# The gate's bias in the threshold layers: written by ScalarE into the projection's tile, in place of two bias matmuls

### What is the reference?

```python
h = jnp.einsum('bnd,ade->bane', feat_in, W)
th = jnp.tanh(h)
attn_src = jnp.einsum('bane,aeo->bano', th, w_src)
attn_dst = jnp.einsum('bane,aeo->bano', th, w_dst)
attn = attn_src + jnp.swapaxes(attn_dst, 2, 3)
attn = jnp.where(attn >= 0, attn, LEAKY_ALPHA * attn)
attn = jnp.where(~adj[:, None, :, :], jnp.float32(-999.0), attn)
attn = jax.nn.softmax(attn, axis=-1)
feat_out = jnp.einsum('banm,bame->bane', attn, h) + b
feat_out = jax.nn.elu(feat_out after the heads are joined)
gate = jax.nn.sigmoid(feat_in @ H_w.T + H_b)
return gate * feat_out + (1.0 - gate) * feat_in
```

### Which lines change?

In the threshold layers the tenth matmul of each gate tile is gone. ScalarE writes the bias row, scaled by 64 and the same on every partition, into both tiles in one instruction (`seed_gate`), right behind `keep_h`, once that has ended. The gate's first product waits for this write and adds to what it finds (`start=False`). The bias is loaded once for all three layers in f32, by three more small transfers in the kernel's opening.

```diff
@@ opening
-        N_CONSTANTS = 6
+        N_CONSTANTS = 9
...
+                for i, layer in enumerate(GATS):
+                    src = a[f"L{layer}_gnn_H_b"].rearrange("(o c) -> o c", o=1).to_broadcast([P, C])
+                    sp.dma_start(gate_bias[:, i, :], src).then_inc(small_loaded, 16)
@@ TensorE, gate_part(g, t, k)
-                        pe.wait_ge(h_sb_ready.sem, h_sb_ready.at(g))
-                    project_part(slot_of[g.layer, H], x_hi[:, g.p], x_lo[:, g.p], t, k, True)
-                    if k == KC - 1:
-                        add_bias(ps_h[:, t, 0:C], g.layer, 1).then_inc(gate_ps_ready.sem, 1)
+                        pe.wait_ge(gate_seeded.sem, gate_seeded.at(g))
+                    slot, last = slot_of[g.layer, H], k == KC - 1
+                    for x, w in ((x_hi, w_hi), (x_hi, w_lo), (x_lo, w_hi)):
+                        ins = nc.tensor.matmul(ps_h[:, t, 0:C], x[:, g.p, k, t * P:(t + 1) * P], w[:, slot, k, :],
+                                               start=False, stop=last and x is x_lo, skip_group_check=True)
+                    if last:
+                        ins.then_inc(gate_ps_ready.sem, 1)
@@ ScalarE
+                def seed_gate(g):
+                    act.wait_ge(h_sb_ready.sem, h_sb_ready.at(g))
+                    row = gate_bias[:, GATS.index(g.layer), :].rearrange("p (o c) -> p o c", o=1).to_broadcast([P, NT, C])
+                    nc.scalar.activation(ps_h[:, :, 0:C], row, ACT.Copy, scale=WSCALE).then_inc(gate_seeded.sem, 1)
@@ ScalarE, in gat_step, first and att_to_gat
                         keep_h(n)
+                        seed_gate(n)
```

More of the change, by code:

```diff
@@ L159, in residual_graph_layers @@
         pick_row = sb("pick_row", [P, 2, P], f16)
+        gate_bias = sb("gate_bias", [P, 3, C])
         bias_col = sb("bias_col", [P, 2, KC])
@@ L364, in residual_graph_layers @@
         vals_ready = Signal(sem("vals_ready"), B, GATS)
+        gate_seeded = Signal(sem("gate_seeded"), B, GATS)
         gate_ps_ready = Signal(sem("gate_ps_ready"), B, GATS, NT)
@@ L1286, in first @@
                         keep_h(g)
+                        seed_gate(g)
                         keep_sd_hi(g)
```

### Where does the old version spend its time?

The page is one execution under the profiler, slowest core; times in us unless marked ns, Lnnn a source line. Parts: engine busy times, 40 slices in busy tenths (PEclk is TensorE's granted clock), DMA queues, the critical chain, the costliest instruction groups (busy, mean ns, idle before and its releaser), DMA issues.

```text
span 2436.0 us, 73012 instructions
## 1 busy us (share of the span) xinstructions
PE 2311.1 (95%) x26624; PEld 1815.5 (75%) x26624; DVE 2117.6 (87%) x4620; ACT 1467.8 (60%) x2603; POOL 1373.4 (56%) x1329
## 2 busy tenths in 40 slices
PE   5899999996999999999997989999999999999995
PEld 4677877875777777777775768778787787787784
DVE  4899999997777777778776799999999999999997
ACT  3566666664566666666665456666666666666663
POOL 2566767775333333333332367777676676777776
PEclk9999999998999999999998999999999999999997
DMA  1222222222221111112111222222222222222221
GB/s 63 96 64 82 75 70 83 75 70 76 62 63 49 54 61 60 50 54 61 54 54 43 64 65 82 81 70 76 82 72 74 84 76 70 83 75 70 83 78 52
DMA packets 149890, 167.76 MB, mean 69 GB/s; under 512 B 45222, under 2 KB 149808, under 8 KB 149808
## 3 DMA queue, kind: packets, MB, share of 16 engines
q1 hardware_dynamic: 114992, 158.25, 20.6%
q10 hardware_dynamic: 34816, 8.40, 1.5%
HBM read 115.09 MB, written 50.33 MB: 68 GB/s over the span
## 4 chain that ended last, share of the span: by engine, by line
PE 60%; DVE 10%; issue 4%; ACT 1%; POOL 1%; DVEq 0%; ACTq 0%; POOLq 0%
PE ps_o L779 7%; PE ps_b L755 7%; PE ps_h L261 6%; PE ps_h L262 6%; PE ps_h L263 6%; PE ps_t L277 5%; PE ps_o L770 4%; PE ps_t L715 4%; PE ps_b L908 3%; PE ps_b L897 2%; PE ps_h L857 2%; PE ps_h L255 2%; PE ps_o L920 2%; DVE masked L1491 2%; DVE stats L285 1%
## 5 line engine op out<-in xcount | busy, mean ns | idle before, releaser
L1391 DVE SCALAR_TENSOR_TENSOR buf_a<-ps_b,mask 128x512 f16<-128x512 f32 x1152 | 766.1, 683 | 52.5 <-PE ps_b L755 44.6
L779 PEld LDWEIGHTS ps_o<-buf_b,buf_a 128*128 128x128 f16 x9216 | 415.5, 98 | 85.9 <-DVE buf_a L1391 3.7
L779 PE MATMUL ps_o<-buf_b,buf_a 128*128 128x66 f16 x9216 | 452.5, 193 | 3.1 <-DVE buf_a L1391 3.1
L261 PE MATMUL ps_h<-w_hi,x_hi 128*128 128x384 f16 x1338 | 439.5, 328 | 10.4 <-DVE x_lo L1364 7.5
L755 PE MATMUL ps_b<-s_parts,pick 128*128 128x256 f16 x2304 | 441.9, 274 | 3.2 <-DVE buf_a L1391 3.1
L262 PE MATMUL ps_h<-w_lo,x_hi 128*128 128x384 f16 x1338 | 439.5, 328 | 0.0
L263 PE MATMUL ps_h<-w_hi,x_lo 128*128 128x384 f16 x1338 | 439.5, 328 | 0.0
L1230 ACT ACTIVATE probs<-masked,neg_max 128x256 f32<-128x256 f32 x384 | 173.2, 501 | 160.3 <-DVE neg_max L1496 158.0
L755 PEld LDWEIGHTS ps_b<-s_parts,pick 128*128 128x128 f16 x2304 | 203.7, 98 | 78.7 <-DVE buf_a L1391 4.1
L1095 ACT ACTIVATE x_hi<-ps_t 128x768 f16<-128x768 f32 x128 | 103.7, 810 | 197.0 <-PE ps_t L277 195.2
L1691 POOL TENSOR_TENSOR buf_b<-buf_g,buf_b 128x792 f16<-128x792 f32 x96 | 157.3, 1639 | 96.2 <-ACT buf_b L1139 96.2
(11 more groups left out here) (127 smaller groups left out, 5633.0 us busy)
## 6 DMA issues: line engine op xcount, KB each, us to landing
x_kept<-x_out SPq DMA_DIRECT2D x96, 384.0 KB, 2.6
x_in<-x_kept SPq DMA_DIRECT2D x96, 384.0 KB, 3.3
x_res<-x_kept SPq DMA_DIRECT2D x96, 384.0 KB, 3.1
x_in<-in_x SPq DMA_DIRECT2D x32, 384.0 KB, 3.4
x_res<-in_x SPq DMA_DIRECT2D x32, 384.0 KB, 3.2
out_x<-x_out SPq DMA_DIRECT2D x32, 384.0 KB, 2.5
mask<-in_adjT ACTq DMA_DIRECT2D x96, 64.0 KB, 1.9
pick<-s_parts SPq DMA_DIRECT2D x192, 6.0 KB
```

The lines of the kernel that those rows point to most:

```text
L261: nc.tensor.matmul(dst, x_part, w_hi[:, w, k, :], start=(k == 0), stop=False)
L779: last = nc.tensor.matmul(sums[:, t, h % HALF].rearrange("p r e -> p (r e)"), w_att[:, h % NW, m, t * P:(t + 1) * P], vals[g.p][:, r, m, h ...
L1391: nc.vector.scalar_tensor_tensor(w_att[:, h % NW], ps_b[:, h % 2, :].rearrange("p (m n) -> p m n", m=NT), 0.0, mask[:, g.p], op0=ALU.is_lt ...
```

### How long did it take before?

| | value |
|---|---|
| measured time | 2434.0 us |
| profiled execution: its own time / span | 2437.81 us / 2436.0 us |
| TensorE (PE) busy | 2311.1 us (95%) |
| VectorE (DVE) busy | 2117.6 us (87%) |
| ScalarE (ACT) busy | 1467.8 us (60%) |
| GpSimd (POOL) busy | 1373.4 us (56%) |
| mean granted TensorE clock | 0.981 of full speed |
| stretch 1700 to 2000 us: PE / DVE / ACT busy | 300.00 / 287.28 / 188.24 us |
| start of `keep_h` in two steps that follow each other | 1910.78 and 1927.32 us |

### What was predicted before the run?

TensorE, never pausing, was taken to set the 16.54 us period. Waits of 0.35 + 0.15 less 0.33 us saved gave +0.17 us a graph, about 16 us over 96, plus perhaps 1 us: 2448 us, 2416 to 2466 (8 in 10).

### What happened to the run time?

Run time went up by 0.87%.

The changed kernel takes 2452.11 us (median of 6 runs, 2451.9 to 2454.97); the kernel before, run beside it, 2433.18 us (2429.28 to 2434.06). The ratio is 1.0087, with a 95% interval of 1.0074 to 1.0099: 18.9 us slower, where 2448 us was forecast.

A forecast was written before the change was run, and what follows sets the result against it.

The forecast's parts named there:

- The saving: On TensorE's path, two bias matmuls a graph go: 0.33 us a graph, about 31 us over 96 graphs.
- The write's own duration: One added ScalarE write of 128x768 between the value copy and the gate's first product: about 0.81 us.
- The first pause: TensorE ahead of the gate's first product, waiting for the bias write: a new pause of about 0.35 us every step.
- The second wait: TensorE ahead of the relative scores, after the delayed score copy and VectorE's steps: about 0.15 us more.
- The sum: Per graph, 0.35 + 0.15 us of TensorE waits less 0.33 us of matmuls: +0.17 us, about 16 us over 96 graphs.
- The way to the other side: ScalarE faster than read, TensorE pausing only 0.2 us: 0.13 us a graph left, 2422 us; faster by over 0.2%: 0.27.
- the steps where layers meet: Steps between one layer and the next: some of the forecast loss was taken off for them, size not stated.
- the opening: Start of the kernel: three added bias transfers, perhaps 1 us.

### Why was the prediction right, and where its account of the waits was not?

**The measured outcome and its cause.** The change made the kernel slower, 2452.11 us against 2433.18. The main cause is the place of the new write in ScalarE's queue: it delays the small score copy behind it by 0.77 us and VectorE's `max_mat`, which needs that copy, by 0.31 us, and TensorE comes to the relative scores, the matmuls that read `max_mat`, before it is there. With a write of the same size to spare memory put into the kernel before, all bias matmuls kept and nobody waiting for the write, the kernel took 2464.85 us against 2430.57. With the score copy put ahead of the exponential in the changed kernel, so that of the two only the write still stood before it, it took 2433.91 us.

**The saving: right.** The prediction counted 0.33 us a step for the two matmuls, from the 0.16 us by which a second one lengthens its group, all on TensorE's path. With both new waits made small, by putting the score copy ahead of the exponential on ScalarE and the broadcast of one head ahead of the gate's first product on TensorE, the period fell to 16.36 us from 16.51. One step of that kernel still shows 0.16 us of waits, which account for the rest of the 0.33. The prediction began from a TensorE that never pauses; it did pause a little, as the relative scores took 0.43 us behind the broadcast ahead of them where 0.37 us is enough.

**The write's own duration: right.** 0.81 us was taken from the copy beside it, and 0.81 us it is. The Trainium skill, page "ScalarE: Activation LUTs", section "What ACT_TABLE_LOAD costs", gives 186 ns plus 0.833 ns per element for such an instruction and about 93 ns of overlap between neighbours. For 768 elements that is, as an estimate from that page, 0.83 us, with the next one starting after 0.73 us. The trace agrees: 0.81 us, and 0.74 us from the write's start to the exponential's.

**The first pause: size right, role wrong.** A pause of 0.35 us ahead of the gate's first product was forecast, the largest term of the cost. It measures 0.29 us in the step forecast (2.23 us behind the start of the values' bias instead of 1.94), 0.43 us in every second step in the middle of a layer, and 0.36 us on average there. But it is not what lengthens the step. With the broadcast of one head moved in front of that product, so that 0.22 us of the pause were filled, the kernel took 2451.93 us: unchanged, since the relative scores still started 4.51 us behind the bias. What failed is reading the sum "0.35 + 0.15 - 0.33" as two separate costs. As a count of the time it holds, because the second wait had been worked out as what was left over behind the first. As an account of the cause it does not: one chain of values' bias, value copy, write, exponential, score copy and `max_mat` sets 4.51 us, however TensorE spends the time before it. Take the first pause away and the second grows by as much; take the second away, and the loss is gone with the first pause still there (a mean period of 16.46 us against 16.51).

**The second wait: right, and it was the one that decides.** The inputs of the relative scores were forecast 0.35 us later than before (1914.75 instead of 1914.40) and came 0.31 us later. TensorE's wait there was forecast at 0.15 us. (The forecast's own two times, 1914.75 and 1914.69, are 0.06 us apart; 0.15 comes out only with the 0.10 us that it had elsewhere between the end of the write and TensorE's start.) Measured, 0.34 us now lie between the broadcast of head 7 and the relative scores where 0.21 did, which is 0.13 us, and their two matmuls take 0.04 us more from start to start. That ScalarE does not pass the exponential to serve the copy is seen in the trace: the copy's input is there 2.10 us behind the bias and it starts at 2.94. By the Trainium skill, page "PSUM — Partial Sum Buffer", section "Engine vs sequencer instructions", the queues of ScalarE, VectorE and GpSimd are strict FIFO; the trace agrees, with those 0.84 us.

**The sum: 4 us low.** A loss of 0.17 us a step was forecast; 0.14 us is measured in the first steps of layer 3 and 0.18 us on average in the middle of each layer, 13 to 17 us over 93 steps. Two small terms were off. About 3 us were taken off for the steps where layers meet, which the timed loss of 18.9 us does not bear out. And the opening was too small: 1 us was allowed for the three bias transfers. TensorE's first instruction starts at 16.83 and 16.88 us in the two profiles without them and at 18.50 to 19.52 us in the four with them, 1.6 to 2.7 us later.

**The way to the other side.** It supposed that TensorE would pause only 0.2 us a step in total, and gave 2422 us. The pauses in the step forecast were 0.29 us and 0.17 us, together 0.46, against 0.33 saved. Only with both exchanges of order did they fall to 0.16 us, and then the kernel took 2425.66 us against 2430.57.

### What carries over to other kernels?

When work moves from a full engine to one with idle time, look at what stands behind the new instruction in that engine's queue: ScalarE was busy 60% of the time, but the write's 0.81 us landed ahead of a 0.36 us copy on which the full engine depended, and cost more than the 0.33 us it freed. Waits that lie on one chain are not separate gains; find the last event that the chain sets, here the relative scores 4.51 us behind the bias, and ask which single delay moves it. The order of two instructions in a queue can decide whether a removal pays: here their exchange brought back 18 us.

### What was not expected?

- Filling most of a pause on TensorE, with the broadcast of a head put ahead of the gate's first product, brought nothing: 2451.93 against 2452.11 us. The pause was time that would have been waited a little later.
- A pause of 0.29 us and one of 0.13 us hardly show in the profile's own account. TensorE's busy share went from 95% to 94%, and the view of waits lists 10.5 us for the first and nothing for the second, because the modelled end of a matmul covers what follows it: the two of a broadcast are given as 0.38 us while the next one starts after 0.22. The distance between starts showed both.
- Three small transfers in the opening moved the first matmul by 1.6 to 2.7 us, although they took the queue for only 1.30 us. Why it is more is open.
- The kernel before hid a delay that the changed one shows. In every second step in the middle of a layer the value copy starts 0.13 us later; before, only 0.06 us of that reached the relative scores, now all of it does, and so these steps lose more (0.18 us a step on average, against 0.14 in the first steps of layer 3). Why the copy is later there is open.
